# Splits with buffers of their own, local projections moved behind the next batch's first products, and a PSUM bank moved from the maxima to the head

**Trace summary.** One profiled execution on the slowest core, in us unless ns is written; L12 is line 12 of the kernel. 1 busy time (PEld: TensorE's weight loads), 2 busy tenths in 40 slices (PEclk: granted clock), 3 DMA queues, 4 the chain that ended last, 5 costly groups with the idle time before them and its releaser, 6 DMA issues.

```text
span 1838.0 us, 24846 instructions
## 1 busy us (share of the span) xinstructions
PE 1602.7 (87%) x8387; PEld 748.5 (41%) x8387; DVE 1363.7 (74%) x2782; ACT 1019.8 (55%) x1939; POOL 688.8 (37%) x1027
## 2 busy tenths in 40 slices
PE   5647899998989888988898989899989987889983
PEld 2411422443344334433443345334433422457762
DVE  4139878887988798879888978898888962627670
ACT  1311376567656774667467646776666676224432
POOL 4111311034513451345134424432145355218882
PEclk7765899999999999999999999999999998899995
DMA  4261133116311631163116211521252101034436
GB/s 145 99 161 65 64 99 110 42 56 163 100 42 55 165 99 42 55 155 107 43 55 172 86 47 55 148 95 50 77 162 56 70 33 42 8 87 85 91 39 195
DMA packets 131732, 161.70 MB, mean 88 GB/s; under 512 B 18780, under 2 KB 98401, under 8 KB 131606
## 3 DMA queue, kind: packets, MB, share of 16 engines
q1 hardware_dynamic: 115734, 148.61, 27.3%
q0 software_dynamic: 13568, 7.31, 2.9%
q10 hardware_dynamic: 2304, 4.20, 0.6%
HBM read 103.36 MB, written 58.52 MB: 88 GB/s over the span
## 4 chain that ended last, share of the span: by engine, by line
PE 44%; DVE 22%; POOL 13%; ACT 7%; issue 6%; DMA 5%; SPq 3%; ACTq 0%; POOLq 0%; DVEq 0%
PE bank L1470 9%; DVE gmax L2057 7%; PE bank L1439 7%; POOL t_d L1305 7%; PE bank L1458 6%; PE bank L1394 6%; DVE cmax L1995 3%; PE bank L1315 2%; PE bank L1497 2%; ACT prob L1816 2%; DMA gparts_d<-parts 2%; PE bank L1507 2%; PE bank L1386 2%; DMA ql_tok<-ql_d 1%; DVE ls L2091 1%
## 5 line engine op out<-in xcount | busy, mean ns | idle before, releaser
L1816 ACT ACTIVATE prob<-bank 128x512 f32<-128x512 f32 x1024 | 573.3, 597 | 267.6 <-PE bank L1458 264.9
L2057 DVE TENSOR_REDUCE gmax<-bank 128x1 f32<-128x512 f32 x1024 | 656.5, 682 | 55.4 <-PE bank L1439 54.0
L1439 PE MATMUL bank<-k_stack,q_stack 96*128 96x512 bf16 x1024 | 399.6, 401 | 46.9 <-DVE gmax L2057 31.5
L1458 PE MATMUL bank<-q_stack,k_stack 99*128 99x512 bf16 x1024 | 388.6, 390 | 43.0 <-ACT prob L1816 36.8
L1470 PE MATMUL bank<-prob,v_tok 128*32 128x512 f32 x2048 | 283.7, 629 | 0.0
L1439 PEld LDWEIGHTS bank<-k_stack,q_stack 96*128 96x128 bf16 x1024 | 101.5, 99 | 277.0 <-DVE gmax L2057 184.7
L1458 PEld LDWEIGHTS bank<-q_stack,k_stack 99*128 99x128 bf16 x1024 | 99.5, 99 | 239.6 <-ACT prob L1816 175.7
L1227 POOL TENSOR_TENSOR lprod<-ql_tok,kv_win 128x640 f32<-128x640 f32 x64 | 102.2, 1618 | 214.2 <-DMA ql_tok<-ql_d 180.9
L1192 POOL TENSOR_TENSOR mv<-stats 128x4 f32<-128x4 f32 x58 | 15.5, 267 | 430.0 <-DVE stats L2029 430.0
L1234 POOL TENSOR_TENSOR lprod<-ls,kv_win 128x640 f32<-128x640 f32 x64 | 81.5, 1295 | 211.5 <-DVE ls L2112 211.5
L1305 POOL DMA_INDIRECT t_d<-kv_win,token_e x80 | 129.2, 1615 | 52.8 <-DVE kv_win L2398 28.7
(11 more groups left out here) (269 smaller groups left out, 2465.4 us busy)
## 6 DMA issues: line engine op xcount, KB each, us to landing
kv_win<-kv_d SPq DMA_DIRECT2D x32, 1280.0 KB, 5.5
gparts_d<-parts SPq DMA_DIRECT2D x48, 256.0 KB
kv_d<-lqkv SPq DMA_DIRECT2D x64, 128.0 KB, 3.9
q_stack<-gparts_d SPq DMA_DIRECT2D x32, 192.0 KB, 3.0
k_stack<-gparts_d SPq DMA_DIRECT2D x16, 384.0 KB, 4.7
rows_d<-rows SPq DMA_DIRECT2D x10, 528.0 KB
cprob<-rows_d SPq DMA_DIRECT2D x8, 660.0 KB, 4.6
x_cm<-in_x_dram SPq DMA_DIRECT2D x8, 512.0 KB, 3.6
```

The lines of the kernel that those rows point to most:

```text
L1439: mm(max_ps[max_bank(n)][:, :], q_stack[quad][0:KROWS, h, i * P:(i + 1) * P], key_slot(b, quad)[0:KROWS, h, j * HN:(j + 1) * HN], start=Tr ...
L1458: mm(score_ps[n % 2][:, :], key_slot(b, quad)[0:KM, h, j * P:(j + 1) * P], q_stack[quad][0:KM, h, half * HN:(half + 1) * HN], start=True, ...
L1816: nc.scalar.activation(prob[:, g % 2, h, :], score_ps[n % 2][:, :], ACT.Exp).then_inc(exp_made, 1)
L2057: v.tensor_reduce(gmax[:, h, i, j:j + 1], max_ps[max_bank(n)][:, :], AX.X, ALU.max)\
```

**Starting point.**

| | before |
|---|---|
| median of 3 runs | 1857.59 us |
| profiled execution, its time | 1839.72 us |
| profiled execution, its span | 1838.0 us |
| TensorE matmul busy | 1602.7 us (87%) |
| VectorE busy | 1363.7 us (74%) |
| ScalarE busy | 1019.8 us (55%) |
| GpSimd busy | 688.8 us (37%) |
| mean granted TensorE clock | 0.927 |
| row maxima, VectorE (line 2057) | 1024 of 682 ns |
| chain that ended last | PE 44%, DVE 22%, POOL 13%, ACT 7% |

**Computes.**

```python
x = conv_attention(x)                 # q, k of 16 channels; energy = q @ k over 1024 x 1024; x + attn @ v
t = to_tokens(x)                      # [8, 1024, 128]
n = layer_norm(t)
x_global = global_mha(n)              # 8 heads of 16, softmax over 1024 keys
x_local = local_mha(n)                # 4 heads of 32, softmax over 5 neighbours
a = norm(n + silu(concat(x_global, x_local) @ w1.T + b1) @ w2.T + b2)
a = norm(a + silu(a @ f1.T + c1) @ f2.T + c2)
t = t + a
t = t + experts(layer_norm(t))        # one expert of 8 for each token, capacity 1280
```

**Patch.** The head has two PSUM banks (0 and 3, early also 4) and the maxima two (1 and 2). The head's turns are taken from the list of steps instead of a fixed list. The split of the global queries uses space in `cprob` (parts and rest), the conv split of every batch but the first uses space in `cprob` for its parts and `a_tok` for its rest, and the split of the global keys keeps `parts` and `split_x`; waits follow the new homes, with one semaphore for each of the two global stores. The local projections of batch a are listed after the first products of batch a+1 (`conv_qk`, `x_tokens`, `conv_v`), and for the last batch after its `global_qk`. The assumed latencies of the stacks in `PARTS` are lower.

```diff
-LOCAL_AFTER = [range(0, 2), range(2, NT)]
...
-EARLY_BANKS = [0, 4, 5]
...
+EARLY_BANKS = [0, 3, 4]
+HEAD_BANKS = 2
 ENDS = 4
-MAX_BANKS = 3
+MAX_BANKS = 2
...
-    "key_stacks": [("sp", 1.4, 8.0)],
-    "query_stacks": [("sp", 1.4, 6.0)],
+    "key_stacks": [("sp", 1.4, 5.2)],
+    "query_stacks": [("sp", 1.4, 3.2)],
...
+    def turns(self, banks):
+
+        return {(self.steps[n][1], self.steps[n][2]): k for k, n in enumerate(self.uses[banks])}
...
-HEAD_PS, EARLY_PS = ("head", 1), ("head", len(EARLY_BANKS))
-TAIL_PS, MAX_PS, SCORE_PS = ("tail", 1), ("max", 3), ("score", 2)
+HEAD_PS, EARLY_PS = ("head", HEAD_BANKS), ("head", len(EARLY_BANKS))
+TAIL_PS, MAX_PS, SCORE_PS = ("tail", 1), ("max", MAX_BANKS), ("score", 2)
+
+
+def split_of(s, a, w, low, after):
+    s.add("split", a, ("split", w), (a, after))
+    s.add("split", a, low, (a, ("split", w)))
 
 
 def head_a(s, a, ps=HEAD_PS):
 
     for h in range(2):
-        s.add("head", a, ("conv_qk", h), (a, ("load_x",)), (a - 1, ("split_low", 2)), banks=ps)
-    s.add("head", a, ("split", 0), (a, ("conv_qk", 1)))
-    s.add("head", a, ("split_low0",), (a, ("split", 0)))
-    s.add("head", a, ("conv_stacks",), (a, ("split_low0",)))
+        s.add("head", a, ("conv_qk", h), (a, ("load_x",)), (a - 1, ("keep",)), banks=ps)
+    split_of(s, a, 0, ("split_low0",), ("conv_qk", 1))
+    s.add("split", a, ("conv_stacks",), (a, ("split_low0",)), (a - 1, ("conv_exp", 1, NT - 1)))
     for h in range(2):
         s.add("head", a, ("x_tokens", h), (a, ("load_x",)), (a - 1, ("keep",)), banks=ps)
     for h in range(2):
         s.add("head", a, ("conv_v", h), banks=ps)
+    if a:
+        local_rows(s, a - 1, ps)
     for t in range(2 * NT):
         s.add("head", a, ("conv_max", t), (a, ("conv_stacks",)), banks=ps)
...
+def local_rows(s, a, ps):
+
+    for i in range(NT):
+        s.add("head", a, ("local_qkv", i), (a, ("a_channels", 1)),
+              (a, ("local_qkv", i - 2)) if i >= 2 else (a - 1, ("local_qkv", i + NT - 2)), banks=ps)
...
 def conv_exp(s, a, h, j, ps, *before):
-    s.add("head", a, ("conv_exp", h, j), (a, ("conv_guard",)), (a, ("weights",)), *before, banks=ps)
+    s.add("head", a, ("conv_exp", h, j), (a, ("conv_guard",)), (a, ("weights",)), (a - 1, ("split_low", 1)),
+          *before, banks=ps)
...
     for w in range(2):
         for h in range(2):
-            s.add("head", a, ("global_qk", w, h), (a, ("a_channels", h)), (a, ("split_low", 1) if w else ("split_low0",)), banks=ps)
-        s.add("head", a, ("split", 1 + w), (a, ("global_qk", w, 1)))
-        s.add("head", a, ("split_low", 1 + w), (a, ("split", 1 + w)))
-        for i in LOCAL_AFTER[w]:
-            s.add("head", a, ("local_qkv", i), (a, ("a_channels", 1)), (a, ("local_qkv", i - 2)), banks=ps)
+            s.add("head", a, ("global_qk", w, h), (a, ("a_channels", h)),
+                  *([(a - 1, ("split_low", 2)), (a, ("split_low0",))] if w else []), banks=ps)
+        split_of(s, a, 1 + w, ("split_low", 1 + w), ("global_qk", w, 1))
+    if a == B - 1:
+        local_rows(s, a, ps)
...
+        def split_home(b, w):
+
+            if w == 1:
+                return flat[:, 0:3 * HN].bitcast(BF16).rearrange("p (s n) -> p s n", s=3), flat[:, 3 * HN:5 * HN]
+            if w == 0 and b:
+                return (flat[:, 5 * HN:8 * HN].bitcast(BF16).rearrange("p (s n) -> p s n", s=3),
+                        a_tok[:, :, :].rearrange("p t c -> p (t c)"))
+            return parts[:, :, :], split_x[:, :]
...
             def split_load(b, use, w, h, rows_, bias, scale):
 
                 ps, free = head_read(act, b, use)
-                if h == 0:
-                    if w:
-                        after(act, split_out, b * 16 + 16)
-                    after(act, gsplit_out, b * 96 + 48 * max(w - 1, 0))
+                if h == 0 and w == 0:
+                    after(act, kept, b * 32)
+                if h == 0 and w == 2:
+                    after(act, split_out, 16)
+                    after(act, gsplit_out[1], b * 48)
...
                 if j == 0 and not (isinstance(b, int) and b == 0):
 
                     head_filled(act, b - 1 if h == 0 else b, ("conv_pv", NT - 1 if h == 0 else HT - 1))
+                    if h == 0:
+                        after(act, gsplit_out[0], b * 48)
```

More of the change, by code:

```diff
@@ L95 @@
               + [("conv_pv", i) for i in range(HT, NT)])
-FIRST_HEAD_TURN = dict(HEAD_TURN)
-FIRST_HEAD_TURN.update({u: HEAD_TURN["conv_exp", 0, 0] + n for n, u in enumerate(FIRST_CONV)})
-assert sorted(FIRST_HEAD_TURN.values()) == list(range(HEAD_TURNS))
-EARLY_BANKS = [0, 4, 5]
-EARLY_USES = HEAD_TURNS + HEAD_TURN["conv_pv", HT - 1] + 1
-EARLY_ON = [len(range(k, EARLY_USES, len(EARLY_BANKS))) for k in range(len(EARLY_BANKS))]
+EARLY_BANKS = [0, 3, 4]
+HEAD_BANKS = 2
 ENDS = 4
-MAX_BANKS = 3
+MAX_BANKS = 2
 TAIL_USES = (
@@ L539, in all_steps @@
     s.keep_from = (B - 1, ("pv_group", 1, GROUPS - 1))
-    return s.plan()
+    return s.plan(), s.turns("head")
 def hybrid_kernel(nc, x, wq, bq, wk, bk, wv, bv, g_in_w, g_in_b, g_out_w, g_out_b, t_in_w, t_in_b, t_out_w,
@@ L717, in hybrid_kernel @@
         split_out = sem("split_out")
-        gsplit_out = sem("gsplit_out")
+        gsplit_out = [sem(f"gsplit_out{w}") for w in range(2)]
         cstacks_in = sem("cstacks_in")
@@ L809, in head_turn @@
         def head_turn(b, use):
-            first = isinstance(b, int) and b == 0
-            return b * HEAD_TURNS + (FIRST_HEAD_TURN if first else HEAD_TURN)[use]
+            return head_turns[b, use]
         def head_seat(b, use):
             n = head_turn(b, use)
-            if isinstance(n, int) and n < EARLY_USES:
+            if n < EARLY_USES:
                 return n % len(EARLY_BANKS), n // len(EARLY_BANKS)
-            return 0, b * HEAD_TURNS + (HEAD_TURN[use] - sum(EARLY_ON[1:]))
+            m = n - EARLY_USES
+            return m % HEAD_BANKS, EARLY_ON[m % HEAD_BANKS] + m // HEAD_BANKS
         def head_fill(pe, b, use):
@@ L850, in max_at @@
             return m // NT, HT * half + m % NT // 2, m % 2
+        flat = cprob[:, :, :].rearrange("p a b -> p (a b)")
+        def split_home(b, w):
[5 more added lines that the diff above has]
+            return parts[:, :, :], split_x[:, :]
         def part_at(w, s):
@@ L890, in end_done @@
             eng.wait_ge(end_free[h][n % 2], sum(END_READERS[n % 2:n + 1:2]))
-        orders = all_steps()
+        orders, head_turns = all_steps()
+        EARLY_USES = head_turns[1, ("conv_pv", HT - 1)] + 1
+        EARLY_ON = [len(range(k, EARLY_USES, len(EARLY_BANKS))) for k in range(len(EARLY_BANKS))]
         def walk(name_, steps):
@@ L1002, in split_low @@
                 for s in range(3):
-                    sp.dma_start(gparts_d[b, w - 1, :, s], parts[:, s, :]).then_inc(gsplit_out, 16)
+                    sp.dma_start(gparts_d[b, w - 1, :, s], split_home(b, w)[0][:, s, :])\
+                      .then_inc(gsplit_out[w - 1], 16)
             def split_low0(b):
                 after(sp, split_step, b * 9 + 3)
-                sp.dma_start(parts_d[b].rearrange("s c n -> c s n"), parts[0:2 * D, :, :]).then_inc(split_out, 16)
+                sp.dma_start(parts_d[b].rearrange("s c n -> c s n"), split_home(b, 0)[0][0:2 * D]).then_inc(split_out, 16)
             def conv_stacks(b):
@@ L1043, in query_stacks @@
                     after(sp, score_full, (b - 1) * 2 * TILES + quad * TILES + TILES // 2 * (h + 1))
-                after(sp, gsplit_out, b * 96 + 48)
+                after(sp, gsplit_out[0], b * 48 + 48)
                 stack_runs(b, 0, q_stack[quad], quad, slice(h * HN, (h + 1) * HN), queries_in[quad][h])
@@ L1049, in key_stacks @@
                 after(sp, score_full, (2 * b + quad - KEY_SLOTS + 1) * TILES)
-                after(sp, gsplit_out, b * 96 + 96)
+                after(sp, gsplit_out[1], b * 48 + 48)
                 stack_runs(b, 1, key_slot(b, quad), quad, slice(0, N), keys_in[quad])
@@ L1356, in conv_qk @@
                 ps, full = head_fill(pe, b, ("conv_qk", h))
+                after(pe, x_in, (b + 1) * 16)
                 mm(ps[0:2 * D, :], cqkT[:, :], x_cm[:, h * HN:(h + 1) * HN], start=True, stop=True).then_inc(full, 1)
@@ L1451, in score_tile @@
                     after(pe, exp_made, u - 1)
-                if isinstance(b, int) and b == 0 and quad == 0 and n < 2:
-                    after(pe, head_free[1 + n], EARLY_ON[1 + n])
+                if isinstance(b, int) and b == 0 and quad == 0 and n == 0:
+                    after(pe, head_free[2], EARLY_ON[2])
                 if n == 0:
@@ L1555, in end_fill @@
                     end_done(pe, h, *END_USES[n - 2])
-                elif END_BANKS[h][n] == 0:
-                    head_done(pe, B - 1, ("local_qkv", NT - 1))
+                elif END_BANKS[h][n] in EARLY_BANKS:
+                    for i in range(HEAD_BANKS):
+                        head_done(pe, B - 1, ("local_qkv", NT - 1 - i))
                 else:
@@ L1736, in split_load @@
```

(21 more changed lines are left out.)

**Outcome.** Change in run time: -1.6%.

The kernel after the change takes 1826.36 us, the median of 4 runs (1821.92 to 1826.89), against 1855.08 us before (4 runs, 1849.46 to 1859.73). The ratio is 0.9841, 95% interval 0.9807 to 0.9875: faster by 29 us, or 1.6%.

A forecast was written before the change was run, and what follows sets the result against it. Neither TensorE nor VectorE was taken as full; the passage between batches waits for key stacks. Saving 3 to 4 us a batch over 7 passages gave 1857.6 - 24 = 1834 us, range 1808 to 1864.

The forecast's parts named there:

- The pause: Between two batches' row maxima: 23 us without one, waiting for the next batch's key stacks; new maxima expected 10 to 15 us earlier.
- The step that failed: At the passage: own split homes remove most of 12 us between query store and key subtraction; moved local projections unblock key stacks.
- the sum: Whole kernel: 1857.6 - 24 = 1834 us, from 3 to 4 us a batch over 7 passages, 21 to 28 us.
- the net cost: PSUM banks: head's second helps conv products a little, maxima's lost third costs; 0 to 1 us a batch for both.
- The way to the other side: VectorE dry at 0.1 to 0.2 us per maximum, late local rows: 2 us a batch more, 1872 us; slower 0.17.

**Why the forecast of 1834 us came out near, and its reason did not hold.**

The forecast was 1834 us (1808 to 1864), with 0.68 for faster; the measured time is 1826.4 us, 29 us less than before where 24 were forecast. Both differences, 1.3% and 1.6%, are under 2%: by a margin of that size both count as the same, to which the forecast gave 0.15. The interval of the measured ratio (0.9807 to 0.9875) leaves no doubt of the sign.

**The pause was read rightly in the main.** The forecast said that the stretch between two batches' row maxima waits for the key stacks: 23.3 us without a maximum, VectorE with 20.7 us of work in 30. The last of the stacks landed some 18 us into that pause; in the other 5 us TensorE had other work first in its order. After the change the pause is 5.6 us, 17.7 less where 10 to 15 were forecast, and VectorE has 27.9 us of work in such a stretch. The two kernels that keep the pauses (before, with 123 us in the six passages between 360 and 1400 us, and before with only the new assumed latencies, 130 us) are the two at 1848 us and more. The change itself and the seven kernels that undo or apply a part of it, with 23 to 68 us in the same passages, take 1817 to 1839 us. Among these eight the time does not follow the pauses any more: 23 us of them go with 1827.6 us, 68 us with 1826.4 and 41 us with 1816.5.

**The step that failed is which part ends it.** The forecast gave it to the buffers of their own, which free the key split from waiting for the query store, and to the local projections moved behind the next products. With one shared buffer again the kernel took 1827.6 us, with the local rows back at their old place 1826.4 us, with both back 1823.6 us. All are level with the 1826.4 us of the change. This does not mean that the buffers are idle in the changed kernel: its key stacks are issued 12.9 us earlier against the last old maximum, and 7.3 of these are the shorter gap between the two stores. It means that the planner, given the list without them, finds another order that is as good. With the shared buffer the two stores are 16.4 us apart again, as they were before, and it costs nothing, for the key stacks are then issued 27 us ahead of the guard rows that close the old batch's maxima. I took a latency for the cause that only mattered because of where the fixed order had put it.

**What brings the gain is the order.** The main cause of the measured outcome is the fixed order that the planner makes of the list: it places the next batch's splits and stacks earlier against the old batch's maxima. In the changed kernel the key stacks are issued 1.4 us before the last old maximum ends instead of 11.5 us after it, and land 5.1 us after it. The splits in a chain of their own, put alone into the kernel before, gave 1838.5 us (ratio 0.9919, 0.9892 to 0.9946), half of the gain, with key stacks issued 44 us before the last old maximum instead of 11.5 us after it. In the head's chain each engine had to take the splits in the head's listed order; free of it, the planner can run past them. The diff has this in the new function `split_of`, and neither the description of the change nor the forecast spoke of it. How the earlier stacks turn into time is not shown, as the pauses and the times of the eight kernels do not go together. The Trainium skill says on its page "Perfetto Trace Analysis", section "Optimization Strategy" under "Identifying Performance Opportunities", that regimes with different limits may gain from being interleaved. The trace agrees in that, with the chain alone, three reductions of the conv maxima stand in the 6.4 us between the old and the new batch, where the kernel before had none in 23.3; what this is worth by itself is not shown.

**The assumed latencies were left out of the sum.** The change lowers two latencies in the planner's table, of the key stacks (8.0 to 5.2 us) and of the query stacks (6.0 to 3.2 us). With 8.0 and 6.0 us put back the kernel took 1836.8 us, some 10 us more; the lower values alone in the kernel before gave 1848.5 us, a ratio of 0.9986 (0.9960 to 1.0012), nothing. Likewise the kernel with the splits listed in the head's chain as before but all else changed took 1832.2 us (ratio 0.9886, 0.9847 to 0.9926, which overlaps that of the change), so the other parts do some of the chain's work. The parts do not add up, and a price for each cannot be given: chain alone is worth 0.8%, all without the latencies 0.9%, all of it 1.6%.

**The banks were priced with the right sign and too low.** The forecast took 0 to 1 us a batch as the net cost, at most 7 us in seven passages, and then left it out of its sum: 24 us is the middle of the 21 to 28 without it. With one bank for the head and three for the maxima the kernel took 1816.5 us, some 10 us less, or 1.4 us for each of seven passages, with an interval that overlaps that of the change. VectorE's waits for a filled bank fell from 71.0 to 28.2 us between 360 and 1400 us. This part of the change seems to work against it.

**The size of the sum was right in part by luck.** 3 to 4 us a batch for seven passages were forecast. The trace shows 7.7 us less in a steady period (176.4 against 184.1, or 181.7 in the second trace of before), 31 us by the end of batch 5, and 20 us given back in the last two batches; its span is 12.8 us shorter. In the steady period TensorE's idle time fell by 3.6 us, as forecast, but its busy time fell by 4.1 us, which the forecast put at nothing; over the whole traces it is 3.0 us idle and 9.8 us busy, and no run shows why. The seven passages were not alike either: three of them had pauses of 14.2, 14.4 and 16.5 us before, not 23. The medians show 29 us, since the kernel before runs 11 to 15 us longer unprofiled than in its two traces. The way to the other side, VectorE dry with two banks and held back by late local rows to 1872 us, did not come: its waits for a filled bank grew from 39.7 to 71.0 us between 360 and 1400 us, while the pauses in the six passages shrank from 123 to 45 us.

What stays open: why the last two batches lose 20 us, why TensorE's busy time fell, where the unprofiled runs of the kernel before spend their 11 to 15 us, and by which step of the planner the latencies help only together with the rest. Chain and latencies together in the kernel before, without the other parts, were not run; the nearest is the change with buffers and local rows both put back, 1823.6 us, which has the new banks as well.

**What to carry to other kernels.**

Where a planner turns a list of steps into fixed orders, every edit of the list is an edit of the schedule: a wait that is taken away may be worth nothing, and a change of a chain's name or of an assumed latency may be worth 10 us. Undoing one part makes a new plan, so it prices the kernel without the part, not the part. Ask of a long latency first whether its work could be issued earlier; with 44 us of lead a 17 us wait is free. And when one change carries five parts, undo them one by one and together: here two could be undone for nothing, one seems to do harm, and what was left by elimination are the two that look like bookkeeping.

**What the runs showed that was not expected.**

Both profiled executions of the kernel before took less time (1839.72 and 1840.91 us) than all 15 unprofiled runs beside the second (1845.66 to 1858.58), while the profiled execution of the changed kernel (1826.89 us) lies within 5 us of its other runs (1821.92 to 1826.42). The kernel before also scatters more: 10 us over the 4 runs beside the change (1849.46 to 1859.73), against 5 us over the 4 of the change. The mean granted clock is part of the picture at most: it was 0.927 and 0.930 in the two profiled executions and 0.919 to 0.928 in the 15, where the runs at 0.919 took 1855.1 and 1857.9 us and the run at 0.928 took 1845.7, but three runs at 0.926 still took 1849 to 1852 us. A trace need not show an execution of the usual length, so compare its time with the median before a difference of two traces is taken for the gain. The cause was not tested.
